# Causal attention written out over 16 groups, with paired row banks and triangles on TensorE

### Which function is being tuned?

```python
x = x + attn(layernorm(x))      # x: (4, 1024, 128) f32
x = x + moe(layernorm(x))       # 8 experts, capacity N/E, shared fallback

def attn(x):                    # 16 heads of 8
    y = layernorm(x, ln_w, ln_b)
    q, k, v = (einsum('bsd,hde->bhse', y, w) for w in (wq, wk, wv))
    scores = einsum('bhse,bhte->bhst', q, k) / sqrt(8) + causal   # -inf above the diagonal
    out = einsum('bhst,bhte->bshe', softmax(scores), v).reshape(...) @ wo
    return out + x
```

### What was edited?

Row pieces are made for two heads at a time, in two neighbouring PSUM banks, and one VectorE instruction reads the pair; there are two such pairs of banks. The ring over these pairs also serves the turned maxima and the turned outputs, so one bank is left for the output sum, three for the columns. For the last piece of a row TensorE first writes the triangle (identity times a bf16 triangle) and adds the scores onto it. The two candidates of a row are joined and negated in one reduction. A group's maxima are turned by one transpose (96 rows) in place of eight. 17 of a group's 24 units are made a group earlier. The loop over batches is written out in full on every engine.

```diff
-LEAD = 3
-TURN_LAG = 9
-ROWS = 3
+LEAD = 17
+BEFORE_TURN = 6
+MASKED_BY_PE = (0, 1, 2, 3)
...
+def row_units(tiles):
+    wide = [(qt, False, hs) for qt in range(tiles // 2, tiles) for hs in range(2)]
+    last = [(qt, True, hs) for hs in range(2) for qt in sorted(range(tiles), key=lambda t: -(t % 4))]
+    out = []
+    while wide or last:
+        out += last[:1] + wide[:1] + last[1:2]
+        wide, last = wide[1:], last[2:]
     return out
...
+    ring = rows(0, 0, NU) + rows(1, 0, BEFORE_TURN) + [("turn", 0)] + rows(1, BEFORE_TURN, LEAD)
...
+        work = rows(i + 1, LEAD, NU) + rows(i + 2, 0, BEFORE_TURN)
+        work += [("turn", i + 1)] * (i + 1 < groups) + rows(i + 2, BEFORE_TURN, LEAD)
...
-        rows = [psum[:, i] for i in range(ROWS)]
-        cols = [psum[:, ROWS + i] for i in range(COLS)]
-        outs = [psum[:, 6], psum[:, 7]]
+        cols = [psum[:, 4 + i] for i in range(COLS)]
+        outs = psum[:, 7]
...
             def _(pe):
-                    pe.matmul(rows[buf][:, 0:w], QS[0:STACK, g, h, qt * P:(qt + 1) * P],
-                              KS[0:STACK, g, h, c * 512:c * 512 + w], start=True, stop=True).then_inc(s_rows, 1)
+                    for x in range(2):
+                        h, bank = 2 * hs + x, psum[:, 2 * buf + x]
...
+                        seeded = last and qt % 4 in MASKED_BY_PE
+                        if seeded:
+                            pe.matmul(bank[:, n - P:n], identb[:], triangle[:], start=True, stop=False, skip_group_check=True)
+                        piece = pe.matmul(bank[:, 0:n], QS[0:STACK, g, h, qt * P:(qt + 1) * P],
+                                          KS[0:STACK, g, h, k0:k0 + n], start=not seeded, stop=True, skip_group_check=True)
+                        piece.then_inc(s_rows, 1)
...
-                    for t in range(T):
-                        last = pe.transpose(dst[0:PARTS * HG, t * P:(t + 1) * P],
-                                            negm[:, g % 2, t].rearrange("p i h -> p (i h)"), identb[:])
+                    pe.transpose(psum[0:MROWS, 2 * buf].bitcast(BF16)[:, 0:P], negm[:, j % 2].rearrange("p c h t -> p (c h t)"),
+                                 identb[:]).then_inc(s_mturn, 1)
...
+                    if kt == 0 and 2 * i + qh > 0:
+                        pe.wait_ge(s_oevac, 2 * i + qh)
...
-                with pe.Fori(0, B - 1) as b:
-                    for g in range(G):
-                        step(*plus(b, g + 1), G, (b, g))
+                for i in range(GROUPS):
                     for k in range(NR):
-                        values(b, g, k)
+                        values(i, k)
+                        j, r = divmod(i * NR + k + AHEAD, NR)
                         for h in range(HG):
+                            if j < GROUPS:
+                                col(j, r, h)
+                            for n in slots[i, k, h]:
+                                fill(n)
...
             def _(act):
+                def evac(i, qh):
+                    act.wait_ge(s_pv, i * NR + ends[qh] + 1)
+                    act.activation(osum[:, qh], outs, ACT.Copy).then_inc(s_oevac, 1)
...
+                            if h == 1 and k in ends:
+                                evac(i, ends.index(k))
...
             def _(dve):
-                        dve.tensor_tensor_reduce(tile, tile, causal[:, 512 - n:], 1.0, MASKED, ALU.add, ALU.max,
-                                                 rowmax[:, w, qt, h:h + 1]).then_inc(s_max, 1)
-                    else:
-                        dve.wait_ge(s_rows, m + 1)
-                        dve.reduce_max(firstmax[:, w, qt - whole, h:h + 1], tile, AX.X).then_inc(s_max, 1)
+                    pair = psum[:, 2 * buf:2 * buf + 2, 0:n]
...
+                        dve.wait_ge(s_rows, done + 2)
+                        dve.reduce_max(c, pair, AX.X).then_inc(s_max, 2)
...
+                    dve.tensor_reduce(negmax[:, j % 2].rearrange("p h t -> p t h"), cand[:, j % 2], AX.X, ALU.max,
+                                      negate=True).then_inc(s_whole, 1)
```

More of the change, by code:

```diff
@@ L42, in attention_plan @@
             rounds.append((qh, kt, q0, (qh + 1) * half - q0))
[L44 to L85, removed]
-    return out
+    return rounds
@@ new lines, in row_units, with unit_width, unit_cost @@
+def row_units(tiles):
[5 more added lines that the diff above has]
+        wide, last = wide[1:], last[2:]
+    return out
+def unit_width(unit):
+    return (unit[0] % 4 + 1) * P if unit[1] else 512
+def unit_cost(unit):
+    return 2 * unit_width(unit) + (400 if unit[1] and unit[0] % 4 not in MASKED_BY_PE else 150)
@@ new lines, in attention_plan, with rows @@
+def attention_plan(rounds, units, groups, HG):
+    NR, NU = len(rounds), len(units)
+    def rows(j, u0, u1):
+        return [("row", j, u) for u in range(u0, u1)] if j < groups else []
+    ring = rows(0, 0, NU) + rows(1, 0, BEFORE_TURN) + [("turn", 0)] + rows(1, BEFORE_TURN, LEAD)
+    slots = {None: range(len(ring))}
+    ends = [max(k for k, r in enumerate(rounds) if r[0] == qh) for qh in range(2)]
+    out_cost = 1000
+    total = sum(unit_cost(u) for u in units) + 2 * out_cost
+    for i in range(groups):
+        work = rows(i + 1, LEAD, NU) + rows(i + 2, 0, BEFORE_TURN)
+        work += [("turn", i + 1)] * (i + 1 < groups) + rows(i + 2, BEFORE_TURN, LEAD)
+        cost = []
+        for k in range(NR):
+            for h in range(HG):
+                cost.append(rounds[(k + AHEAD) % NR][3] + 150 + (2 * rounds[k][3] if h == 0 else 0))
+        whole, spent, done, at = sum(cost), 0, 0, 0
+        for k in range(NR):
+            for h in range(HG):
+                begin = len(ring)
+                if i > 0 and (k, h) == (1, 2):
+                    ring.append(("out", i - 1, 1))
+                    done += out_cost
+                if (k, h) == (ends[0] + 2, 0):
+                    ring.append(("out", i, 0))
+                    done += out_cost
+                spent += cost[HG * k + h]
+                while at < len(work):
+                    need = unit_cost(units[work[at][2]]) if work[at][0] == "row" else 0
+                    if (done + need / 2) * whole > spent * total:
+                        break
+                    ring.append(work[at])
+                    done += need
+                    at += 1
+                if (k, h) == (NR - 1, HG - 1):
+                    ring += work[at:]
+                slots[i, k, h] = range(begin, len(ring))
+    slots["end"] = range(len(ring), len(ring) + 1)
+    ring.append(("out", groups - 1, 1))
+    return ring, slots
@@ L110, in build @@
     assert D == P and H * HD == P and S % 512 == 0
[L112 to L120, removed]
+    rounds = attention_rounds(S)
+    units = row_units(T)
+    ring, slots = attention_plan(rounds, units, B * G, HG)
+    NR, NU = len(rounds), len(units)
     diag = [r for r, (qh, kt, q0, n) in enumerate(rounds) if kt * P == q0]
@@ L164, in build @@
         causal = sb_attention("causal", [P, 512])
+        triangle = sb_attention("triangle", [P, P], BF16)
         sorted_rows = nc.dram_tensor("sorted_rows", [E * CAP + N, ROW], F32).ap()
@@ L235, in prepare @@
 def prepare(nc, sem, load_group, L):
-    (x, ln_w, ln_b, wq, wk, wv, tokens, ident, psum, qd, kd, vd, QS, KS, causal, s_init, s_st, STORES) = (
-        L[n] for n in "x ln_w ln_b wq wk wv tokens ident psum qd kd vd QS KS causal s_init s_st STORES".split())
+    (x, ln_w, ln_b, wq, wk, wv, tokens, ident, psum, qd, kd, vd, QS, KS, causal, triangle, s_init, s_st, STORES) = (
+        L[n] for n in "x ln_w ln_b wq wk wv tokens ident psum qd kd vd QS KS causal triangle s_init s_st STORES".split())
     B, S, D, H, HD, HG, G, T, CH, VW, VWIN, VALL, QSCALE = (
@@ L328, in _ @@
                                    base=0, pattern=[[-1, P]], channel_multiplier=1).then_inc(s_init, 1)
+                pool.wait_ge(s_init, 4)
+                pool.tensor_copy(triangle[:], causal[:, 512 - P:]).then_inc(s_init, 1)
                 def add(b):
@@ L525, in attention @@
 def attention(nc, sem, load, L):
-    (identb, ident, psum, QS, KS, VS, causal, attn, s_init, s_ld, empty, sorted_rows, s_empty, s_fill) = (
-        L[n] for n in "identb ident psum QS KS VS causal attn s_init s_ld empty sorted_rows s_empty s_fill".split())
+    (identb, ident, psum, QS, KS, VS, causal, triangle, attn, s_init, s_ld, empty, sorted_rows, s_empty, s_fill) = (
+        L[n] for n in "identb ident psum QS KS VS causal triangle attn s_init s_ld empty sorted_rows s_empty s_fill".split())
     E, CAP, ROW, wo, rw, rb, wo_s, rwT, rb_s, s_proj, s_st, STORES = (
@@ L541, in attention @@
     B, S, D, H, HD, HG, G, T, VW, VWIN, STACK = (L[n] for n in "B S D H HD HG G T VW VWIN STACK".split())
[L542 to L546, removed]
-    HQ = 512
[L548 to L573, removed]
+    rounds, units, ring, slots, NR, NU, diag = (L[n] for n in "rounds units ring slots NR NU diag".split())
+    GROUPS = B * G
+    HQ = 512
+    NT = HQ // P
```

(245 more changed lines are left out.)

177 lines of the change are left out of this document (58 added, 119 removed).

### What does the profiler show before the change?

The page is one execution under the profiler, slowest core; times in us unless marked ns, Lnnn a source line. Parts: engine busy times, 40 slices in busy tenths (PEclk is TensorE's granted clock), DMA queues, the critical chain, the costliest instruction groups (busy, mean ns, idle before and its releaser), DMA issues. The chain is left out here.

```text
span 822.5 us, 16398 instructions
## 1 busy us (share of the span) xinstructions
PE 690.5 (84%) x4324; PEld 317.9 (39%) x4324; DVE 549.6 (67%) x1766; ACT 460.6 (56%) x1002; POOL 223.7 (27%) x329
## 2 busy tenths in 40 slices
PE   0744397999999989999979999999987879968984
PEld 0522022333333333333323333333323856845763
DVE  3998397888888868888868888888600758211222
ACT  1454003777777747767757777767875545334430
POOL 8557000122121121121121221221222001761454
PEclk9966555999999989999999999999998859997997
DMA  6233522010210110211210101100081500433530
GB/s 112 78 142 132 177 85 85 24 52 26 68 52 27 67 59 18 72 36 38 72 41 36 61 23 61 63 11 2 2 210 35 124 1 19 155 134 123 148 105 22
DMA packets 65323, 57.50 MB, mean 70 GB/s; under 512 B 31569, under 2 KB 58962, under 8 KB 62928
## 3 DMA queue, kind: packets, MB, share of 16 engines
q1 hardware_dynamic: 54080, 48.08, 19.1%
q0 software_dynamic: 2560, 6.03, 2.0%
q10 hardware_dynamic: 8592, 2.30, 1.3%
HBM read 34.65 MB, written 21.64 MB: 68 GB/s over the span
## 5 line engine op out<-in xcount | busy, mean ns | idle before, releaser
L818 ACT ACTIVATE probs<-psum 128x512 f32<-128x512 f32 (+3 forms) x768 | 323.5, 499 | 148.1 <-PE psum L728 144.8
L707 PE MATMUL psum<-KS,QS 72*128 72x512 bf16 (+3 forms) x768 | 245.6, 350 | 36.2 <-PEq L293 22.2
L872 DVE CUSTOM_DVE_ANT_0 psum<-psum,causal 128x128 f32<-128x128 f32 (+3 forms) x512 | 246.2, 504 | 39.5 <-PE psum L707 38.3
L728 PE MATMUL psum<-QS,KS 128*128 128x512 bf16 (+3 forms) x768 | 235.3, 334 | 9.4 <-ACT probs L818 5.2
L876 DVE TENSOR_REDUCE firstmax<-psum 128x1 f32<-128x512 f32 x256 | 176.0, 687 | 52.6 <-PE psum L707 52.1
L743 PE MATMUL psum<-probs,VS 128*32 128x512 f32 (+3 forms) x1536 | 166.8, 506 | 8.1 <-issue 7.4
L685 POOL TENSOR_SCALAR_AFFINE_SELECT probs<-probs 128x512 f32<-128x512 f32 x128 | 81.2, 634 | 320.5 <-ACT probs L818 320.5
L728 PEld LDWEIGHTS psum<-QS,KS 128*128 128x128 bf16 x768 | 73.1, 98 | 190.6 <-ACT probs L818 135.9
L707 PEld LDWEIGHTS psum<-KS,QS 72*128 72x128 bf16 x768 | 74.7, 99 | 132.4 <-DVE rowmax L872 43.2
L872 DVE DVE_READ_ACCUMULATOR2_ANT rowmax<- 128x1 f32 x512 | 72.1, 141 | 0.6
L1237 POOL DMA_INDIRECT sorted_rows<-rowbuf,slot x32 | 31.5, 985 | 69.3 <-DVE slot L1460 59.9
(11 more groups left out here) (160 smaller groups left out, 612.2 us busy)
## 6 DMA issues: line engine op xcount, KB each, us to landing
QS<-q_parts SPq DMA_DIRECT2D x48, 192.0 KB
KS<-k_parts SPq DMA_DIRECT2D x48, 192.0 KB
sorted_rows<-empty SPq DMA_DIRECT2D x1, 4112.0 KB, 17.9
w_s<-in_L_ffn_w_dram SPq DMA_DIRECT2D x16, 256.0 KB, 4.4
VS<-v_columns SPq DMA_DIRECT2D x16, 236.0 KB
q_parts<-parts SPq DMA_DIRECT2D x8, 384.0 KB, 2.6
k_parts<-parts SPq DMA_DIRECT2D x8, 384.0 KB, 3.3
v_columns<-vwin SPq DMA_DIRECT2D x8, 334.0 KB, 3.7
```

Of the source, the lines that this page charges most:

```text
L707: pe.matmul(rows[buf][:, 0:w], QS[0:STACK, g, h, qt * P:(qt + 1) * P], KS[0:STACK, g, h, c * 512:c * 512 + w], start=True, stop=True).then ...
L728: pe.matmul(cols[c % COLS][:, 0:n], KS[:, g, h, kt * P:(kt + 1) * P], QS[:, g, h, q0:q0 + n], start=True, stop=True).then_inc(s_cols, 1)
L818: act.activation(probs[:, r % 4, h, 0:n], cols[(r * HG + h) % COLS][:, 0:n], ACT.Exp).then_inc(s_exp, 1)
L872: dve.tensor_tensor_reduce(tile, tile, causal[:, 512 - n:], 1.0, MASKED, ALU.add, ALU.max, rowmax[:, w, qt, h:h + 1]).then_inc(s_max, 1)
```

### How long did it take before?

| | us |
|---|---|
| Median of three runs (lowest, highest) | 824.22 (823.83, 824.71) |
| The profiled execution, own time | 824.7 |
| Its span | 822.5 |
| PE, DVE, ACT, POOL busy in the span | 690.5, 549.6, 460.6, 223.7 |
| DVE, row maxima: with triangle (L872, x512) and without (L876, x256) | 246.2 and 176.0 |
| PE, values matmuls (L743) | 166.8 |
| ACT, exponentials (L818) | 323.5 |

### Faster or slower?

The edit cost 3.4% of the run time.

The changed kernel takes 851.35 us (850.79 to 852.81, 4 runs) against 824.03 us of the kernel before in the same runs: 1.0338 times, 95% interval 1.0316 to 1.036, or 27 us slower. The profiled execution took 850.79 us, its span is 849.1 us.

A forecast was written before the change was run, and what follows sets the result against it. The prediction took VectorE and TensorE together to bound steady attention, with TensorE the limit after the change. Savings of 24 us (groups), 10 (loop ends) and 8 (prologue) summed to 42 us, giving 782 us, range 758 to 812.

The forecast's parts named there:

- VectorE's work per group falls to about 23 us: Steady attention: 24 paired maxima cost VectorE about 23 us per group, against 26.4 us before.
- the forecast's own slope and fixed part: VectorE's row maxima: 1.09 ns per element plus a fixed 0.15 us, from the 128- and 512-wide pieces.
- TensorE needs only about 26 of the 31.1 us of a group: Steady attention: 15.5 us of row and column matmuls plus 10.4 of values matmuls per group; the busy share misleads.
- VectorE's relief is therefore worth 24 us: Steady attention: TensorE becomes the limit, 28.7 us per group against 30.4 without loop ends, 24 us over 14 groups.
- Pairing the maxima only halves VectorE's instructions: Row maxima in attention: the change halves VectorE's instructions, giving 24 paired maxima per group at about 23 us.
- The triangles add 1.7 us per group, 3 with their weight loads: TensorE in attention: 32 triangle matmuls of 128 columns add 1.7 us per group, 3 with weight loads.
- The strongest way to slower: TensorE's order already limits; exposed triangles and output-bank stalls add 67 us against 18 regained, 873 us; slower 0.10.
- Three loop ends give back 10 us: Ends of the batch loops: writing the loops out removes three, 3.5 us each, 10 us.
- The prologue gives back 8 us: Prologue, VectorE full at half clock: 41 pairs instead of 84 pieces give about 8 us, TensorE then limiting.
- The output bank's copy is mostly hidden: Single output bank: ScalarE's copy falls between two halves, mostly hidden behind the same round's columns and pieces.

### Why was the prediction wrong?

782 us was predicted, with 758 to 812 as the range and 0.88 for faster; 851.35 us was measured. The main cause of the slowdown is the units of two banks (pairs, each read by one VectorE instruction). With VectorE reading and returning each bank by itself (single reads) and nothing else altered, the kernel took 829.55 us, 21.8 us less, although VectorE then worked 22 us longer (375.0 us of maxima against 353.1). The second cause is the 512 triangle matmuls: leaving the triangle out of the row maxima gave 835.57 us with the pairs and 815.45 us with single reads, so they cost 14 to 16 us. The loops written out gave back about 7 us by the trace (not tried alone). From 824 us, less 7 for the loops, plus 14 for the triangles and 22 for the pairs, one comes to 853; all else together, VectorE's relief included, came to about 1 us.

- *VectorE's work per group falls to about 23 us.* Right: the paired maxima took 353.1 us over 16 groups, 22.1 each (the forecast's own slope and fixed part give 23.7).
- *TensorE needs only about 26 of the 31.1 us of a group, its busy share misleads, and VectorE's relief is therefore worth 24 us.* This is the step that failed first. With single reads, no triangles in the row maxima and the rest of the change in place, the kernel took 815.45 us, 8.7 less than before, of which the loops explain 7.4; a group took 30.5 us against 30.8 without the loop ends, where 28.7 had been forecast with the triangles on top. The forecast took the 5 us per group by which TensorE's work falls short of the period for room that only VectorE's reads kept closed. But in 360 us of the kernel before, TensorE's weight loads waited 88.0 us for ScalarE's exponentials and 43.0 for the row maxima, and the time in which no matmul ran for want of a row maximum was 8.0 us. The count of 26 us also left out TensorE's turns (16.8 us of matmuls for the outputs and 8.6 for the maxima in 14 groups, 1.8 each). What exactly sets the 30.5 us stays open. The triangles moved alone, in the kernel before, made it 9.0 us slower (832.09 against 823.14 us), with VectorE 18 us less busy; if they cost there the 14 to 16 us that they cost in the changed kernel, that relief gave back 5 to 7 us, by this estimate. The Trainium skill (Perfetto Trace Analysis, Identifying the Most-Contended Engine) holds matmul busy time for a poor measure of the distance to the roofline. This trace agrees: the triangles stream some 27 us (512 of 128 columns at 0.42 ns), and moved onto a TensorE busy 116.53 of 120 us, with VectorE relieved, they cost 9.0. But the room behind the busy share was not free.
- *Pairing the maxima only halves VectorE's instructions.* Here a term is missing, and it is the largest: nothing was set down for the unit of two banks itself, and it cost 21.8 us. A pair can be read only when both banks are written, and it comes back only when 1.22 us of reading are over; with two pairs in flight TensorE's waits for VectorE (with no matmul running) rose from 8.0 to 26.3 us in 360 us, VectorE's for TensorE from 58.5 to 97.1. With single reads TensorE's waits were 9.8 us. With single reads, but both banks given back only after the second read, the kernel took 835.85 us: the late start costs about 15.5 us, the late return 6.3. Whether a third pair in flight would do as well was not tried. The Trainium skill (Perfetto Trace Analysis, Optimizing Scalar/DVE Operations) says that larger operations help where the engine is saturated, and that breaking up instructions may help where VectorE is not saturated but makes bubbles on other engines. The runs agree with the second: VectorE was busy 84.22 of 120 us with pairs, and splitting them gave 21.8 us.
- *The triangles add 1.7 us per group, 3 with their weight loads.* Right as work: 27 us over 16 groups at 1.7, and in the timeline the next matmul starts some 60 ns after a triangle. As time they cost 14 to 16 us, since part of them falls into waits. The strongest way to slower, 873 us, had TensorE's order as the limit and the triangles exposed; that was right in kind, but it priced them at 51 us and the output bank at 16, where TensorE stood 5.7 us for it in all of attention, and it did not have the pairs. That its total lies only 22 us above the measured time is luck.
- *Three loop ends give back 10 us.* There were two, with 7.4 us of waiting, 3.7 each: the price of one was right, the count not. No such stretch is left after.
- *The prologue gives back 8 us.* It gave nothing: 41 pairs are 82 pieces, nearly the 84 of before, and the first exponential came at 136.85 us instead of 135.14. TensorE, forecast as the limit there, was busy 18.89 of 25 us. The pairs act as in the steady part, here at a granted clock of 0.50 (1.2 GHz): VectorE was busy 19.70 of 25 us, with single reads 25.00. The copy of the first turned maxima came at 132.3 us, before at 124.8, and with single reads at 125.3.
- *The output bank's copy is mostly hidden.* The trace bears this out: TensorE stood 3.7 us for it in 360 us. It was not tried by itself. Nor was the end of attention: the last group took 43.4 us from the copy of its turned maxima to the last output copy, where it took 37.2, and TensorE stood 3.7 us of that for GpSimd's parts of the maxima. The forecast had nothing for it.

### What carries over to other kernels?

Before pricing the relief of an engine, read how long the engine that sets the order waits for it, and for the others: here no matmul ran for want of a row maximum in 8 us of 360, and TensorE's weight loads waited twice as long for ScalarE as for VectorE. When work moves to an engine that is busy nearly all of a stretch, give it a price of its own, between nothing and all of its length: here the triangles cost 14 to 16 of the 27 us that they stream. And when two engines hand buffers back and forth with two units in flight, a smaller unit can be worth more than fewer instructions: one read per bank cost VectorE 22 us of work and saved 22 us of time.

### What did the runs show of the hardware?

A VectorE maximum over two PSUM banks of 512 took 1,222 ns, one over a single bank 685 to 687: by its own length a pair saves some 150 ns, as the slope over the widths of the single pieces had it. In VectorE's busy time less comes of it: 384 pairs took 353.1 us and 768 singles 375.0, so each pair saved 57 ns (21.9 us over 384). The rest is overlap in the records of successive maxima: 768 singles of 551 ns on average would be 423 us end to end, 384 pairs of 954 ns 366. A 128-column matmul with another stationary operand, put ahead of a matmul into the same bank, started about 60 ns ahead of it in the timeline (202.00 and 202.07 us) at a granted clock of 1.00; in time each of the 512 cost 28 to 31 ns (14.1 and 15.8 us over 512).
